# Statistics and norm of a batch of layer 0's attention, moved into the pass in front of the one that uses them

## The diff under test

For every batch but the first, statistics and norm move one pass forward. DVE makes the statistics of batch `nxt + 1` behind unit 37, and POOL makes the norm of batch `nxt + 1` between `maxima(b, 3)` and `maxima(nxt, 0)`. Pass -1 makes those of batch 0 where they were and those of batch 1 at the new place; pass 6 has no further batch to prepare. The wait for the load of batches 1 to 7 (`x_in`) goes along with batch 1. Nothing else is moved, and the instructions are the same in number.

```diff
 # POOL
-                if it.after:
-                    pool.wait_ge(mv1_done, nxt + 1)
-                    pool.wait_ge(hT_filled, nxt)
-                    norm(nc, half, x_all[:, nxt], mv1, rstd1, r1_step, nxt, xh1, xh1_ready)
+
+                def norm_of(bb):
+                    pool.wait_ge(mv1_done, bb + 1)
+                    pool.wait_ge(hT_filled, bb)
+                    norm(nc, half, x_all[:, bb], mv1, rstd1, r1_step, bb, xh1, xh1_ready)
+
+                if it.after and not it.here:
+                    norm_of(0)
...
                 if it.here:
                     maxima(b, 3)
+                if it.after and not (isinstance(nxt, int) and nxt == B - 1):
+                    norm_of(nxt + 1)
                 if it.after:
                     maxima(nxt, 0)
 # DVE
-                if it.after:
-                    if not it.here:
-                        dve.wait_ge(x0_in, 16)
-                    elif not it.before:
+                def statistics_of(bb):
+                    if isinstance(bb, int) and bb == 1:
                         dve.wait_ge(x_in, 16)
-                    dve.wait_ge(xh1_ready, nxt)
-                    statistics(x_all[:, nxt], st1, mv1, st1_done, mv1_done, nxt)
+                    dve.wait_ge(xh1_ready, bb)
+                    statistics(x_all[:, bb], st1, mv1, st1_done, mv1_done, bb)
+
                 work = {}
+                if it.after and not it.here:
+                    dve.wait_ge(x0_in, 16)
+                    statistics_of(0)
+                if it.after and not (isinstance(nxt, int) and nxt == B - 1):
+                    work |= {37: lambda: statistics_of(nxt + 1)}
```

## What the kernel has to compute

```python
h = _layernorm(x, axis=-1) * (1 + ca) + sa
x = x + ga * _L0_attn_ref(h, ...)      # q, k, v from h; softmax(q k / sqrt(8)) v; output projection
h = _layernorm(x, axis=-1) * (1 + cb) + sb
x = x + gb * _L0_ffn_ref(h, ...)       # router, top 128 tokens of each expert
```

## The kernel as it stood

| | |
|---|---|
| median of 3 runs | 1116.97 us (1114.78 to 1120.07) |
| profiled execution, time | 1119.82 us |
| profiled execution, span of its instructions | 1118.1 us |
| PE busy | 940.1 us, 84% |
| DVE busy | 762.4 us, 68% |
| ACT busy | 588.9 us, 53% |
| POOL busy | 460.7 us, 41% |
| mean granted clock of PE | 0.919 |

### Its profile

One profiled execution on the slowest core, in us unless ns is written; L12 is line 12 of the kernel. 1 busy time (PEld: TensorE's weight loads), 2 busy tenths in 40 slices (PEclk: granted clock), 3 DMA queues, 4 the chain that ended last, 5 costly groups with the idle time before them and its releaser, 6 DMA issues. The chain is left out here.

```text
span 1118.1 us, 23986 instructions
## 1 busy us (share of the span) xinstructions
PE 940.1 (84%) x7376; PEld 611.1 (55%) x7376; DVE 762.4 (68%) x1940; ACT 588.9 (53%) x1257; POOL 460.7 (41%) x632
## 2 busy tenths in 40 slices
PE   5389898989798989995489999999898889986982
PEld 3023333323233323332388888888887789986761
DVE  2578887878688888889288756656656556663552
ACT  1038776767577777774224434534533565754551
POOL 5121313223132323120334555754753445765772
PEclk9569999989899999998599899998999889998996
DMA  4523323323241515250440000100100112223332
GB/s 134 133 101 87 121 78 117 83 98 100 85 107 40 159 44 155 96 168 1 145 175 20 20 23 25 32 23 24 31 19 21 48 33 60 68 65 103 107 92 76
DMA packets 56333, 87.11 MB, mean 78 GB/s; under 512 B 10388, under 2 KB 41186, under 8 KB 55568
## 3 DMA queue, kind: packets, MB, share of 16 engines
q1 hardware_dynamic: 45392, 53.75, 16.9%
q0 software_dynamic: 10816, 31.84, 8.0%
HBM read 45.83 MB, written 40.24 MB: 77 GB/s over the span
## 5 line engine op out<-in xcount | busy, mean ns | idle before, releaser
L680 DVE TENSOR_REDUCE nmax<-ps_s 128x1 f32<-128x512 f32 x512 | 321.5, 681 | 66.2 <-PE ps_s L861 64.4
L574 ACT ACTIVATE p_ring<-ps_t 128x512 f32<-128x512 f32 x512 | 286.7, 598 | 130.4 <-PE ps_t L872 127.8
L861 PE MATMUL ps_s<-k_stack,q_stack 56*128 56x512 bf16 x512 | 183.5, 407 | 35.4 <-DMA q_stack<-q_parts_dram 16.5
L872 PE MATMUL ps_t<-q_stack,k_stack 59*128 59x512 bf16 x512 | 187.0, 394 | 5.7 <-ACT p_ring L574 2.5
L885 PE MATMUL ps_av<-p_ring,v_ext 128*32 128x256 f32 x2048 | 167.5, 400 | 3.5 <-ACT att L584 2.3
L861 PEld LDWEIGHTS ps_s<-k_stack,q_stack 56*128 56x128 bf16 x512 | 39.9, 94 | 166.8 <-DVE nmax L680 91.2
L1399 POOL DMA_INDIRECT back_dram<-weights,target x78 | 88.7, 1138 | 77.7 <-DVE weights L2000 56.2
L1665 ACT ACTIVATE weights<-a,wtile 128x128 f32<-128x128 f32 x312 | 89.2, 373 | 36.7 <-PE a L2264 36.2
L1413 POOL DMA_INDIRECT rows_dram<-hrow,slot x64 | 65.6, 1025 | 79.8 <-DVE y L1763 48.1
L2275 PE MATMUL a<-wtile,weights 128*128 128x128 f32 x624 | 86.8, 284 | 13.4 <-DVE weights L2000 7.7
L1572 ACT ACTIVATE hid<-a 128x512 f32<-128x512 f32 x64 | 38.2, 597 | 112.5 <-PE a L2085 112.1
(11 more groups left out here) (279 smaller groups left out, 1543.0 us busy)
## 6 DMA issues: line engine op xcount, KB each, us to landing
rows_dram<-wmod POOLq DMA_DIRECT2D x8, 2340.0 KB, 8.4
k_stack<-k_parts_dram SPq DMA_DIRECT2D x32, 192.0 KB
q_stack<-q_parts_dram SPq DMA_DIRECT2D x32, 192.0 KB
xt<-rows_dram SPq DMA_DIRECT2D x78, 65.0 KB, 1.8
wall<-in_wall SPq DMA_DIRECT2D x1, 4112.0 KB, 12.3
q_parts_dram<-q_parts SPq DMA_DIRECT2D x32, 128.0 KB, 2.4
weights<-back_dram SPq DMA_DIRECT2D x8, 512.0 KB, 4.4
k_parts_dram<-k_parts SPq DMA_DIRECT2D x24, 128.0 KB, 2.3
```

What stands on the lines that cost most here:

```text
L574: nc.scalar.activation(probs[:, u % RING, :], ps_t[u % TBANKS][:], ACT.Exp, scale=HD ** -0.5).then_inc(exp_done, 1)
L680: nc.vector.tensor_reduce(nmax[:, js, n:n + 1], ps_s[u % SBANKS][:], AX.X, ALU.max, negate=True).then_inc(max_done, 1)
L861: nc.tensor.matmul(ps_s[u % SBANKS][:], q_stack[par][row:row + STACK, c, quarter(t)], k_stack[par][row:row + STACK, c, :], start=True, sto ...
L872: nc.tensor.matmul(ps_t[u % TBANKS][:], k_stack[par][rows_, c, quarter(t)], q_stack[par][rows_, c, :], start=True, stop=True).then_inc(t_f ...
```

## Timing with the edit

The kernel now needs 0.65% less time.

The changed kernel takes 1111.51 us (median of 10 runs, 1108.42 to 1119.22), the kernel before on the same chip 1119.5 us (10 runs). The ratio is 0.9935, with a 95% interval of 0.991 to 0.996: 0.65% faster. The forecast was 1108, faster, in a range of 1102 to 1115.

What follows compares the result with a forecast made beforehand. PE was taken to set the pace, DVE close behind. Span 1118.1 - 6.2 (net of moves) - 5.5 (clock) = 1106.4, plus 1.7 for execution time over span: 1108.1, forecast 1108 us; range 1102 to 1115.

Steps and rivals of the forecast that it cites:

- The wait at the start: Start of passes 0 to 6: PE no longer idles at the xh transposes for POOL's norm; gain 11.9 us in sum.
- the 0.59 us that I took for the transposes: Start of a pass: transposing a normed batch adds 0.59 us to units 0 to 5, giving 3.38 us.
- pass 7 as model: Pass 7 has no next batch; its 2.79 us from unit 0 to 5 stood for what is left elsewhere.
- The cost of the statistics: DVE's statistics at unit 37: cost 1.26 us in pass -1, 0.9 in pass 0, 0.7 each in passes 1 to 5.
- The port: Router of unit 40: DVE's prob_now, with two SBUF inputs, may be held by POOL's norm; 0.2 us taken per pass.
- The bound of 1.25 us: Upper bound in passes 1 to 5: prob_now is held until POOL's norm ends, 1.25 us.
- the rival: prob_now held to the norm's end, PE stalling 1.7 us in passes 1 to 5: 5 us more, 1113.1; chance 0.15.
- The clock: Units 5 to 16 of passes 2, 3 and 6: without the second idleness no clock fall, gain 5.5 us.
- The rival that they come from the idleness before unit 0 alone: Clock falls stay because 0.8 to 0.9 us idleness before unit 0 remains; 1113.6 or 1110.8 us; chance 0.17.
- the sentence on POOL's queue: Start of a pass: maxima(b, 1) and the rows_dram fill come 4 us earlier, where nobody waits for them; no cost.
- The list of what would make the prediction wrong: PE's wait at units 41 to 45 above 1.5 us, clock falls elsewhere, or changed hole length at the loop's turn.

## Review

### Why the prediction was right

*The wait at the start* was the step that carried it, and it held: no idle time at the transposes, and 10.6 us of the 11.9. The missing 1.3 us are the 0.59 us that I took for the transposes and pass 7 as model: unit 0 to 5 takes 3.63 us and not 3.38 in pass 5, and pass 0 gave 1.6 and not 1.9. The run with the statistics alone shows that the gain is PE's wait for the norm; while that wait is there, taking DVE's eight instructions away gives nothing of its own.

*The cost of the statistics* had the right mechanism, and the right size where nothing covers it (1.25 for 1.26 in pass -1). In passes 1 to 5 it is 0.33 to 0.43, just under the range of 0.45 to 1.7 and well under the 0.7 that I put in the sum: ACT's 0.21 to 0.30 us were used up, and the 0.2 us that I had added for the port did not come. In pass 0 it is 0.56, under the 0.7 to 1.26 that I had allowed.

*The port.* The bound of 1.25 us and my 0.2 were both on a real mechanism, and that it cost nothing here is luck of the place. prob_now starts inside a POOL instruction that does not hold it. I had reckoned where in the norm it would fall, and had weighed the pause between POOL's instructions; what decided was the third instruction with its four elements, which I named only as an argument against the rival (L107 works on four elements too, but is over before prob_now comes). One unit earlier the cost is 0.5 us per pass: prob_now takes 0.88 us instead of 0.19 beside POOL's fourth instruction. What the Trainium skill says (SBUF — State Buffer, "Who interferes with whom") is borne out by that run: two SBUF inputs on DVE against a POOL instruction that reads SBUF. By its strict reading prob_now should have been held in the changed kernel too, by the third instruction; there the trace differs, with 0.19 us.

*The clock* held: 5.4 us in the three passes for the forecast 5.5, and the run with the wait put back brings the falls back. The rival that they come from the idleness before unit 0 alone is out. I missed that pass 0 and pass 4, which start at the lower clock, can lose 0.9 us.

*The step that failed* is the sentence on POOL's queue: that the fill of rows_dram comes earlier by 4 us "at the start of a pass, where nobody waits for them". At the loop's turn PE waits for the DMA engines to bring that packet of q8, and the fill costs 3.6 us there. The trace of before had what was needed: the hole's second part, PE's packet of q8 in it, and the 8.4 us of the fill. I had looked at the queues of instructions past which the fill moves and not at what else the DMA engines carry in those 8 us. The list of what would make the prediction wrong did name a change of the hole's length; by that sign it was wrong at the turn.

*The number* was in part luck. The forecast span was 1106.4 us and the measured one is 1111.3: of the 4.9 us between, 3.8 are the hole and 1.0 was lost behind pass 7, while the other misses of the table cancel (-1.3 at the starts and -0.9 in passes 0 and 4 against +1.8 for the statistics and +0.4 in pass -1). And the median that I started from was that of three runs, 1117.0; over ten runs it is 1119.5, so that the profiled execution of 1119.8 was an ordinary one and not 2.9 us slow, as I had taken it.

### What to carry to other kernels

An instruction that is moved out of a queue moves everything behind it forward: look for large DMAs among that, and for what else the DMA engines have to bring in their new place, above all the program itself where a loop turns. An insertion costs what the engine's idle time at that place does not cover; look for a wait in front of which it can stand, as the 0.95 us before the logits. And a stall of 1.7 us can cost twice its length, when PE's clock falls behind it: the falls in the kernel before cost 1.3 to 2.8 us more.

### What the runs showed of the hardware

- The packet of queue q8 on which PE waits at the loop's turn (PE's program, as inferred above) was held back by another queue's large transfer: with 2340 KB under way it started 4.20 us behind PE's first score, with half of it 2.64, with none 0.43.
- Waits of PE of 1.5 to 1.7 us at one place in a pass, some 3 us behind another of 0.8 to 0.9, were followed by a fall from 2.4 to 1.2 GHz in three passes of five in each of two traces, and waits of 2.45 to 2.82 us by one in all five. In the seven traces without them the granted clock stayed at 1.00 in units 5 to 16 of the same five passes (1, 2, 3, 5 and 6).
- A DVE TENSOR_TENSOR of two SBUF inputs was held by a POOL TENSOR_TENSOR over 128x512 until 0.05 us behind its end, and not by one over 128x4 that lasts as long (1.04 us) and was 0.49 to 0.73 us old when it started.
